# Lone variance sums of a linear-attention encoder as two one-pass products of rounded squares and remainders, on eight Trainium2 cores

## The chip, the cores and the metric

The program runs on the eight cores of one Trainium2 chip. Each core takes one of eight batches (1024 tokens of 128 features) and computes all of it; the cores exchange nothing. The time is device microseconds of the slowest core. A core has five engines that run side by side and wait for one another by semaphores: PE (TensorE, products), VectorE (DVE in the profile), ScalarE (ACT), GpSimd (POOL), and SyncE (SP), which here only starts transfers.

## The reference

An encoder of four layers, between two normalizations, and a gated network behind it:

```python
def _encoder_layer(x, Wq, bq, ...):
    h = _layernorm(x, ln1_s, ln1_b)
    q, k, v = h @ Wq + bq, h @ Wk + bk, h @ Wv + bv     # 16 heads of 8
    attn = _linear_attention(q, k, v)                   # elu(q) + 1, elu(k) + 1
    x = x + (attn @ Wo + bo)
    h = _layernorm(x, ln2_s, ln2_b)
    h = jax.nn.relu(h @ W1 + b1) @ W2 + b2
    return x + h
...
x = x + _layernorm(encoder(_layernorm(x)))              # 4 layers, T 1024, D 128
h = silu((x @ w1.T) * s1) * ((x @ w2.T) * s2)           # ternary weights, 512 wide
h = gelu((h @ h1.T) * s); h = gelu((h @ h2.T) * s)
x = x + _layernorm((h @ w3.T) * s)
```

Every normalization subtracts the mean over the 128 features and divides by the root of the variance plus 1e-5. All arrays are float32.

## The kernel before

The residual xc lies in SBUF with the features on the partitions and the 1024 tokens in the free dimension, cut into four segments of 256 tokens (s = 0 to 3). It is kept centred (the mean over features is taken out of the weights that write to it), so a normalization needs the variance alone. There are eight of them in the encoder, j = 0 to 7: j = 2l ahead of attention in layer l, j = 2l + 1 ahead of its feed-forward part; the final one (S) goes another way.

A product of PE in float32 takes several passes. Where the kernel wants one pass for a product it writes an operand as a rounded high part in the type float32r (hhi, whi, ahi) and the remainder (hlo, wlo, alo), and adds three one-pass products. Variance sums are not split: the squares sq are float32 and the product with a matrix of ones (pe_var, line 593) is exact, two records in the profile.

The steps of one normalization, segment by segment: ScalarE (act_square, line 454) or GpSimd (pool_square, line 516) squares the residual; PE sums the squares over the features into a PSUM bank (line 593); ScalarE takes ln (line 460) and exp (line 465) of it in place; VectorE multiplies the residual by it twice, once into the rounded hhi (dve_hi, line 324) and once in full into hf (dve_full, line 334; for the last segment of an even j into PSUM, line 331); GpSimd subtracts the two into hlo (lo, line 341; VectorE does that for the last segment of an even j, from PSUM). PE then has its products: in attention kv_hi and kv_lo (lines 607, 608, 616) by segment, keys and values into one bank, and q_hi and q_lo (632, 633, 639) by half; in the feed-forward part w1_hi (699, 700) and w1_lo (708), then the second matrix (622 to 624). Behind the keys ScalarE and VectorE form kp and qp (lines 351, 357), and PE sums over the tokens (pe_kvsum, line 649).

The order of every engine's work is written out by hand in its block; an engine takes its instructions in that order and stops at a wait. Between two layers ("the boundary") the second matrix of a layer still writes segments 2 and 3 of the residual (dve_add_ffn, line 399) while the normalization j = 2l of the next layer already runs for segments 0 and 1. There PE has: sums of segments 0 and 1, products of the last segment, sum of segment 2, kv_hi of segments 0 and 1, kv_lo of segment 0, sum of segment 3, and so on. A lone sum is one that stands by itself between one-pass products: segment 2 and segment 3 of an even j, segment 3 of an odd j.

The weights of the gated network (fw, 11 slots of 512 columns) are split in idle stretches of the encoder: act_f_hi (line 509) the high halves, pool_f_lo (line 545) the low ones, and dve_low_max (line 406) takes the largest low half, which says at the end whether these weights are exact in the high half. They are ternary, so it is zero, and the program takes the branch without the low halves.

## Time and profile before

| | |
|---|---|
| time, median of 3 runs | 181.2 us (181.16 to 181.77) |
| profiled execution, slowest core (5): first to last instruction | 179.6 us |
| spans of the eight cores | 178.4 to 179.6 us |
| PE busy | 168.3 us (94%) |
| VectorE busy | 138.1 us (77%) |
| ScalarE busy | 128.9 us (72%) |
| GpSimd busy | 79.7 us (44%) |
| chain that ended last | PE 77%, VectorE 8%, ScalarE 7% of the span |
| exact sums (line 593) on the chain | 8% of the span |

The time of the profiled execution itself is not printed on the page; its span stands 1.6 us under the median of the timed runs. Products on PE overlap, so a record of a one-pass product of 256 columns lasts 0.28 us while the next starts 0.12 behind it: busy time of PE is not the sum of its slots, and the chain of waits, which cuts them at their ends, is the better view of what a product takes. PE's granted clock is at its full level (2.4 GHz) through the encoder.

### The profile page before, as it was taken

Reading aid. Unit: us, or ns where it says so; the run is one execution under the profiler, and the core shown is the slowest. Engines: PE = TensorE matmul, PEld = TensorE weight load, DVE = VectorE, ACT = ScalarE, POOL = GpSimd, SP = SyncE. Lnnn points to the kernel's source line nnn. Section 1 sums busy time; section 2 is a strip of 40 time slices with the busy share of each in tenths; the row PEclk is TensorE's granted clock in tenths of the full one; section 3 lists DMA queues with packets and bytes.
Section 4 is the critical chain, followed back from the end, with each engine's and each line's share of the span. In section 5 each row is a group of like instructions: output and inputs, shape, how many; then the busy total and the mean of one; then the engine's idle time right before and its main releaser. Section 6 shows DMA issues by size and latency. Waiting matters only on the chain.

```text
span 179.6 us, 3155 instructions; the slowest of 8 cores (178.4 to 179.6 us)
## 1 busy us (share of the span) xinstructions
PE 168.3 (94%) x986; PEld 143.7 (80%) x986; DVE 138.1 (77%) x348; ACT 128.9 (72%) x326; POOL 79.7 (44%) x110
## 2 busy tenths in 40 slices
PE   7698999999999999999999999999699799999990
PEld 7587878989787989887989875999678488888890
DVE  6675978787888798988898978898699474665374
ACT  2365867787797786887786877657883299999663
POOL 2364084776674777674727653501167220000030
PEclk9999999999999999999999999999999999999999
DMA  5899805000006000000000000000000000000002
GB/s 97 254 287 327 302 0 177 1 4 0 2 0 175 5 0 0 0 5 0 0 0 4 0 0 0 2 4 0 5 0 0 0 0 4 0 0 0 0 25 97
DMA packets 2905, 7.98 MB, mean 44 GB/s; under 512 B 452, under 2 KB 1220, under 8 KB 2760
## 3 DMA queue, kind: packets, MB, share of 16 engines
q1 hardware_dynamic: 2744, 7.75, 14.3%
q8 instruction: 9, 0.15, 0.3%
q14 instruction: 8, 0.07, 0.1%
q10 hardware_dynamic: 144, 0.02, 0.1%
HBM read 7.25 MB, written 0.52 MB: 43 GB/s over the span
## 4 chain that ended last, share of the span: by engine, by line
PE 77%; DVE 8%; ACT 7%; DMA 3%; issue 2%; POOL 1%; DVEq 0%; ACTq 0%; POOLq 0%
PE bank L910 9%; PE bank L915 9%; PE bank L593 8%; PE bank L699 4%; PE bank L649 4%; PE bank L700 4%; PE bank L708 4%; PE bank L677 4%; PE bank L622 4%; PE bank L624 4%; PE bank L623 4%; PE bank L581 4%; PE bank L658 3%; DMA vec<-vecs 3%; PE bank L616 2%
## 5 line engine op out<-in xcount | busy, mean ns | idle before, releaser
L341 POOL TENSOR_TENSOR hlo<-hf,hhi 127x256 fp32r<-127x256 f32 x28 | 20.5, 740 | 12.2 <-DVE hf L334 11.2
L460 ACT ACTIVATE bank<-bank 128x256 f32<-128x256 f32 x32 | 11.7, 365 | 12.5 <-PE bank L593 12.1
L529 POOL TENSOR_TENSOR wlo<-wall,whi 128x512 fp32r<-128x512 f32 (+1 forms) x12 | 14.3, 1196 | 13.6 <-ACT whi L439 13.6
L393 DVE SCALAR_TENSOR_TENSOR alo<-bank,ahi 128x512 fp32r<-128x512 f32 x32 | 19.7, 680 | 0.1
L324 DVE TENSOR_TENSOR hhi<-xc,bank 127x256 fp32r<-127x256 f32 x32 | 13.4, 418 | 7.7 <-ACT bank L465 7.4
L593 PE MATMUL bank<-sq,ones 128*128 128x256 f32 x64 | 18.8, 396 | 0.5 <-ACT sq L454 0.4
L502 ACT ACTIVATE ahi<-bank 128x512 fp32r<-128x512 f32 x32 | 16.5, 605 | 3.6 <-PE bank L708 3.6
L699 PE MATMUL bank<-hhi,whi 128*128 128x256 f32 x64 | 17.2, 304 | 0.1
L622 PE MATMUL bank<-ahi,whi 128*128 128x256 f32 (+1 forms) x52 | 16.6, 318 | 0.0
L624 PE MATMUL bank<-alo,whi 128*128 128x256 f32 (+1 forms) x52 | 15.9, 306 | 0.0
L623 PE MATMUL bank<-ahi,wlo 128*128 128x256 f32 (+1 forms) x52 | 15.9, 306 | 0.0
L700 PE MATMUL bank<-hhi,wlo 128*128 128x256 f32 x64 | 15.7, 282 | 0.0
L454 ACT ACTIVATE sq<-xc 128x256 f32<-128x256 f32 x27 | 10.9, 414 | 6.6 <-DVE xc L399 2.9
L516 POOL TENSOR_TENSOR sq<-xc 128x256 f32<-128x256 f32 x9 | 5.5, 612 | 21.0 <-DVE xc L399 9.1
L915 PE MATMUL bank<-alo,fhi 128*128 128x512 f32 (+1 forms) x44 | 14.2, 374 | 0.1
L910 PE MATMUL bank<-ahi,fhi 128*128 128x512 f32 (+1 forms) x44 | 14.2, 374 | 0.0
L545 POOL TENSOR_TENSOR flo<-fw,fhi 128x512 fp32r<-128x512 f32 x11 | 13.9, 1280 | 0.0
L593 PEld LDWEIGHTS bank<-sq,ones 128*128 128x128 f32 x64 | 10.3, 189 | 3.7 <-ACT sq L454 2.4
L699 PEld LDWEIGHTS bank<-hhi,whi 128*128 128x128 f32 x64 | 12.1, 188 | 1.4 <-DVE hf L334 0.8
L910 PE MATMUL bank<-ghi,fhi 128*128 128x512 f32 (+1 forms) x36 | 12.8, 370 | 0.0
L915 PE MATMUL bank<-glo,fhi 128*128 128x512 f32 (+1 forms) x36 | 12.7, 367 | 0.0
L465 ACT ACTIVATE bank<-bank 128x256 f32<-128x256 f32 x32 | 11.9, 373 | 0.7
(165 smaller groups left out, 500.2 us busy)
## 6 DMA issues: line engine op xcount, KB each, us to landing
fw<-fpack SPq DMA_DIRECT2D x1, 2816.0 KB, 16.2
wall<-wpack SPq DMA_DIRECT2D x3, 448.0 KB, 3.9
wall<-wpack SPq DMA_DIRECT2D x4, 320.0 KB, 6.6
xt<-x SPq DMA_DIRECT2D x2, 256.0 KB, 5.4
emb<-embed SPq DMA_DIRECT2D x2, 256.0 KB, 5.5
out<-ob SPq DMA_DIRECT2D x4, 128.0 KB, 1.9
wall<-wpack SPq DMA_DIRECT2D x1, 256.0 KB, 8.1
wall<-wpack SPq DMA_DIRECT2D x1, 192.0 KB, 5.5
```

Of the source, the lines that this page charges most:

```text
L341: engine.tensor_tensor(feats(hlo)[:, seg(s)], product, feats(hhi)[:, seg(s)], ALU.subtract).then_inc(lo_done[s], 1)
L393: dve.scalar_tensor_tensor(alo[:, m, tile(t)], bank(4 * t + m), 0.0, ahi[:, m, tile(t)], ALU.max, ALU.subtract).then_inc(rlo_done, 1)
L502: act.activation(ahi[:, m, tile(t)], bank(4 * t + m), ACT.Relu).then_inc(rhi_done, 1)
L529: pool.tensor_tensor(wlo[:, l % 2, cols], wall[:, l % 2, cols], whi[:, l % 2, cols], ALU.subtract).then_inc(done, 1)
L593: pe.matmul(rstd(j, s), ones[:, :], sq[:, seg(s)], start=True, stop=True).then_inc(var_done, 1)
L622: pe.matmul(out_ap, lhi, rhi, start=start, stop=False)
L623: pe.matmul(out_ap, llo, rhi, start=False, stop=False)
L624: return pe.matmul(out_ap, lhi, rlo, start=False, stop=stop)
L699: pe.matmul(o, whi[:, l % 2, w1_cols(m)], hhi[:, seg(s)], start=s % SPT == 0, stop=False)
L700: pe.matmul(o, wlo[:, l % 2, w1_cols(m)], hhi[:, seg(s)], start=False, stop=False)
L910: pe.matmul(out_ap, fhi[:, w], xh, start=start, stop=False)
L915: return pe.matmul(out_ap, fhi[:, w], xl, start=False, stop=stop)
```

## The change

For the lone sums of j > 0 the squares are now made twice: exact on GpSimd (sq), and rounded on ScalarE (sqh, float32r). VectorE subtracts them (sql), and PE sums sqh and sql with a float32r matrix of ones, in two one-pass products into one bank. That is segment 3 for j = 1 to 7 and segment 2 for j = 2, 4, 6: ten sums. sqh and sql hold half a row (512 columns), so segment 2 and segment 3 have a place each.

The helper functions (new):

```diff
+        def split_squares(j, s):
+
+            return s == SEGS - 1 and j > 0 or s == SPT and j > 0 and j % 2 == 0
...
+        def dve_square_lo(j, s):
+
+            dve = nc.vector
+            n = splits_before(j, s) + 1
+            dve.wait_ge(sqh_done, n)
+            dve.wait_ge(sq_done[s], j + 1)
+            dve.tensor_tensor(sql[:, part(s)], sq[:, seg(s)], sqh[:, part(s)], ALU.subtract).then_inc(sql_done, 1)
...
+        def act_square_hi(j, s):
+            act = nc.scalar
+            act.wait_ge(x_ready[s], j + 1)
+            after(act, var_done, SEGS * (j - 1) + s + 1)
+            act.activation(sqh[:, part(s)], xc[:, seg(s)], ACT.Square).then_inc(sqh_done, 1)
...
-            pe.matmul(rstd(j, s), ones[:, :], sq[:, seg(s)], start=True, stop=True).then_inc(var_done, 1)
+            if split_squares(j, s):
+                pe.wait_ge(sql_done, splits_before(j, s) + 1)
...
+                pe.matmul(rstd(j, s), ones_r[:, :], sqh[:, part(s)], start=True, stop=False)
+                pe.matmul(rstd(j, s), ones_r[:, :], sql[:, part(s)], start=False, stop=True).then_inc(var_done, 1)
```

The engines' order. At a boundary ScalarE's squares become sqh in the same places; in the middle stages (odd j), where GpSimd squares segment 3 already, ScalarE has one square more:

```diff
@@ ScalarE @@
                     act_ln_var(n, 1)
+                    act_square_hi(n, 3)
                     act_rstd(n, 1)
...
-                        act_square(n + 1, 2)
+                        act_square_hi(n + 1, 2)
@@ VectorE, middle stage @@
                     for s in range(SEGS):
                         dve_hi(2 * l + 1, s)
                         dve_full(2 * l + 1, s)
+                        if s == 0:
+                            dve_square_lo(2 * l + 1, 3)
@@ GpSimd @@
                     pool_centre(l)
...
+                    pool_f_lo(new[:2])
                     pool_w2_lo(l)
...
                         pool_w1_lo(l + 1)
-                        pool_f_lo(f_slots(l)[:2])
+                        pool_square(2 * l + 2, 2)
```

The rest of the moves show in the engines' queues. VectorE at the boundary in front of layer 2, before: xc<-bank4 and xc<-bank5 are the adds of segments 2 and 3, bank1, bank2, bank4 and bank6 the scales of segments 0 to 3.

```order
L399 SCALAR_TENSOR_TENSOR xc<-bank4,cent,xc 128x256
L308 TENSOR_REDUCE rsum<-wall 128x5
L324 TENSOR_TENSOR hhi<-xc,bank1 127x256
L334 TENSOR_TENSOR hf<-xc,bank1 127x256
L324 TENSOR_TENSOR hhi<-xc,bank2 127x256
L399 SCALAR_TENSOR_TENSOR xc<-bank5,cent,xc 128x256
L334 TENSOR_TENSOR hf<-xc,bank2 127x256
L406 TENSOR_REDUCE lomax<-flo 128x1
L324 TENSOR_TENSOR hhi<-xc,bank4 127x256
L334 TENSOR_TENSOR hf<-xc,bank4 127x256
L406 TENSOR_REDUCE lomax<-flo 128x1
L324 TENSOR_TENSOR hhi<-xc,bank6 127x256
```

With the change:

```order
L418 SCALAR_TENSOR_TENSOR xc<-bank4,cent,xc 128x256
L319 TENSOR_REDUCE rsum<-wall 128x5
L360 TENSOR_TENSOR sql<-sq,sqh 128x256
L335 TENSOR_TENSOR hhi<-xc,bank1 127x256
L345 TENSOR_TENSOR hf<-xc,bank1 127x256
L418 SCALAR_TENSOR_TENSOR xc<-bank5,cent,xc 128x256
L335 TENSOR_TENSOR hhi<-xc,bank2 127x256
L345 TENSOR_TENSOR hf<-xc,bank2 127x256
L360 TENSOR_TENSOR sql<-sq,sqh 128x256
L335 TENSOR_TENSOR hhi<-xc,bank4 127x256
L345 TENSOR_TENSOR hf<-xc,bank4 127x256
L425 TENSOR_REDUCE lomax<-flo 128x1 x2
```

The two remainders (sql) are new, the add of segment 3 stands ahead of hi of segment 1 and not behind it, and both low_max come behind hf of segment 2.

GpSimd at the same boundary, before: wlo is a low half of the layer's weights, flo of the ternary ones; the operation on wall is the centring.

```order
L529 TENSOR_TENSOR wlo<-wall,whi 128x512
L545 TENSOR_TENSOR flo<-fw,fhi 128x512 x2
L341 TENSOR_TENSOR hlo<-hf,hhi 127x256 x3
L521 TENSOR_SCALAR rsum<-rsum 128x5
L524 TENSOR_TENSOR wall<-wall,rsum 128x640
L529 TENSOR_TENSOR wlo<-wall,whi 128x512
L545 TENSOR_TENSOR flo<-fw,fhi 128x512 x2
```

With the change:

```order
L554 TENSOR_TENSOR wlo<-wall,whi 128x512
L541 TENSOR_TENSOR sq<-xc 128x256
L352 TENSOR_TENSOR hlo<-hf,hhi 127x256
L541 TENSOR_TENSOR sq<-xc 128x256
L352 TENSOR_TENSOR hlo<-hf,hhi 127x256 x2
L546 TENSOR_SCALAR rsum<-rsum 128x5
L549 TENSOR_TENSOR wall<-wall,rsum 128x640
L570 TENSOR_TENSOR flo<-fw,fhi 128x512 x2
L554 TENSOR_TENSOR wlo<-wall,whi 128x512
```

Two squares are new, one behind the low part of segment 0, and two flo come behind the centring and no longer ahead of the low parts.

PE at the same boundary, from kv_lo of segment 0 on, before: bank6 takes the sum of segment 3, bank1 the first half of q, bank0 and bank7 keys and values of segments 1 and 2.

```order
L616 MATMUL bank3<-whi,hlo 128x256 x2
L593 MATMUL bank6<-sq,ones 128x256
L616 MATMUL bank0<-whi,hlo 128x256 x2
L607 MATMUL bank7<-whi,hhi 128x256
L608 MATMUL bank7<-wlo,hhi 128x256
...
L632 MATMUL bank1<-hhi,whi 128x512
L633 MATMUL bank1<-hhi,wlo 128x512
L639 MATMUL bank1<-hlo,whi 128x512
L616 MATMUL bank7<-whi,hlo 128x256 x2
```

With the change:

```order
L648 MATMUL bank3<-whi,hlo 128x256 x2
L664 MATMUL bank1<-hhi,whi 128x512
L665 MATMUL bank1<-hhi,wlo 128x512
L622 MATMUL bank6<-sqh,ones_r 128x256
L623 MATMUL bank6<-sql,ones_r 128x256
L648 MATMUL bank0<-whi,hlo 128x256 x2
L671 MATMUL bank1<-hlo,whi 128x512
L639 MATMUL bank7<-whi,hhi 128x256
L640 MATMUL bank7<-wlo,hhi 128x256
...
L648 MATMUL bank7<-whi,hlo 128x256 x2
```

q_hi (bank1<-hhi) stands ahead of the sum of segment 3, which is now two products, and q_lo (bank1<-hlo) ahead of kv_hi of segment 2.

A matrix of ones in float32r is set by GpSimd at the program's start (ones_r). Transfers and SP's queue are as before.

## Rows read from the trace of the kernel before

**Rows 1.** the page's first part: engine busy us (share of the span) xinstructions
```profile
PE 168.3 (94%) x986; PEld 143.7 (80%) x986; DVE 138.1 (77%) x348; ACT 128.9 (72%) x326; POOL 79.7 (44%) x110
```

**Rows 2.** chain of waits, 66 to 78 us: start us, us, engine, tile, line, records
```profile
70.63 0.43 PE bank L593 x2
...
71.06 0.12 PE bank L607
...
72.24 0.43 PE bank L593 x2
...
75.86 1.91 PE bank L649 x16
```

**Rows 3.** VectorE's timeline, 67.5 to 78.8: start us, us, line, operation [idle before <-who ended it]
```profile
68.39 0.48 DVE L399 SCALAR_TENSOR_TENSOR xc<-bank,cent,xc 128x256 f32<-128x256 f32 x1 [0.49 <-PE bank L624]
...
69.82 0.42 DVE L324 TENSOR_TENSOR hhi<-xc,bank 127x256 fp32r<-127x256 f32 x1 [0.21 <-ACT bank L465]
...
70.49 0.42 DVE L324 TENSOR_TENSOR hhi<-xc,bank 127x256 fp32r<-127x256 f32 x1
...
70.82 0.48 DVE L399 SCALAR_TENSOR_TENSOR xc<-bank,cent,xc 128x256 f32<-128x256 f32 x1
...
71.55 0.68 DVE L406 TENSOR_REDUCE lomax<-flo 128x1 f32<-128x512 f32 x1
...
73.68 0.42 DVE L324 TENSOR_TENSOR hhi<-xc,bank 127x256 fp32r<-127x256 f32 x1 [0.20 <-ACT bank L465]
...
76.14 0.74 DVE L351 SCALAR_TENSOR_TENSOR kp<-kp,bank 128x256 f32<-128x256 f32 x2
```

**Rows 4.** chain of waits over the whole span, the longest pieces
```profile
44.91 0.74 POOL hlo L341
...
45.70 0.50 PE bank L616 x2
...
49.00 1.79 PE bank L649 x16
...
59.01 0.43 PE bank L593 x2
```

**Rows 5.** lines by form: VectorE at line 1057; busy us, mean ns of one, idle before
```profile
L1057 DVE TENSOR_TENSOR alo<-g,ahi 128x256 fp32r<-128x256 f32 x2 | 0.9, 426 | 1.0 <-ACT g L1052 1.0
```

**Rows 6.** GpSimd's timeline, 54 to 62 (middle stage of layer 1)
```profile
56.26 0.61 POOL L516 TENSOR_TENSOR sq<-xc 128x256 f32<-128x256 f32 x1 [1.99 <-PE bank L593]
...
57.27 0.61 POOL L516 TENSOR_TENSOR sq<-xc 128x256 f32<-128x256 f32 x1 [0.39 <-DVE xc L386]
...
57.99 2.27 POOL L341 TENSOR_TENSOR hlo<-hf,hhi 127x256 fp32r<-127x256 f32 x3
```

**Rows 7.** GpSimd's timeline, 67.5 to 78.8 (boundary in front of layer 2)
```profile
70.71 0.73 POOL L341 TENSOR_TENSOR hlo<-hf,hhi 127x256 fp32r<-127x256 f32 x1 [0.75 <-DVE hf L334]
...
71.77 0.73 POOL L341 TENSOR_TENSOR hlo<-hf,hhi 127x256 fp32r<-127x256 f32 x1 [0.33 <-DVE hf L334]
...
77.39 1.28 POOL L529 TENSOR_TENSOR wlo<-wall,whi 128x512 fp32r<-128x512 f32 x1 [2.08 <-ACT whi L439]
```

**Rows 8.** VectorE's timeline, 133 to 137.5 (gated network)
```profile
135.61 0.82 DVE L974 TENSOR_TENSOR alo<-g,ahi 128x512 fp32r<-128x512 f32 x1
...
136.87 0.68 DVE L974 TENSOR_TENSOR alo<-g,ahi 128x512 fp32r<-128x512 f32 x1
```

**Rows 9.** GpSimd's timeline, 130 to 141
```profile
133.31 2.56 POOL L974 TENSOR_TENSOR alo<-g,ahi 128x512 fp32r<-128x512 f32 x2 [1.04 <-ACT ahi L969]
```

**Rows 10.** line 779 on GpSimd: duration ns min/median/max, first and last start us, forms
```profile
L779 POOL TENSOR_TENSOR ru<-mvu,eps x2: 196/424/653, 131.3 to 135.8; 128x2 f32<-128x2 f32 x2
```

**Rows 11.** ScalarE's timeline, 67.5 to 78.8
```profile
72.71 0.37 ACT L460 ACTIVATE bank<-bank 128x256 f32<-128x256 f32 x1 [0.65 <-PE bank L593]
...
73.25 0.40 ACT L465 ACTIVATE bank<-bank 128x256 f32<-128x256 f32 x1
```

**Rows 12.** VectorE's timeline, 40.5 to 49.5 (boundary in front of layer 1)
```profile
46.47 0.42 DVE L324 TENSOR_TENSOR hhi<-xc,bank 127x256 fp32r<-127x256 f32 x1 [0.44 <-ACT bank L465]
```

More of the change, by code:

```diff
@@ L88, in encoder_ffn @@
         sq, hf = sb("sq", [P, T]), sb("hf", [P, T])
+        sqh, sql = sb("sqh", [P, NT], F32R), sb("sql", [P, NT], F32R)
+        ones_r = sb("ones_r", [P, P], F32R)
         hhi, hlo = sb("hhi", [P, T], F32R), sb("hlo", [P, T], F32R)
@@ L145, in encoder_ffn @@
         var_done, ln_done, rstd_done = sems("var_done ln_done rstd_done")
+        sqh_done, sql_done, ones_r_set = sems("sqh_done sql_done ones_r_set")
         hi_done = sem("hi_done")
@@ L207, in rstd, with splits_before @@
             return bank(VAR[j % 2][s])[:, 0:SEG]
+        def split_squares(j, s):
+            return s == SEGS - 1 and j > 0 or s == SPT and j > 0 and j % 2 == 0
+        def splits_before(j, s):
+            return sum(split_squares(i, k) for i in range(j + 1) for k in range(SEGS) if (i, k) < (j, s))
         def on_psum(j, s):
@@ L592, in pe_var @@
                 pe.wait_ge(hf_done[0], j + 1)
-            pe.matmul(rstd(j, s), ones[:, :], sq[:, seg(s)], start=True, stop=True).then_inc(var_done, 1)
+            if split_squares(j, s):
+                pe.wait_ge(sql_done, splits_before(j, s) + 1)
+                if j == 1:
+                    pe.wait_ge(ones_r_set, 1)
+                pe.matmul(rstd(j, s), ones_r[:, :], sqh[:, part(s)], start=True, stop=False)
+                pe.matmul(rstd(j, s), ones_r[:, :], sql[:, part(s)], start=False, stop=True).then_inc(var_done, 1)
+            else:
+                pe.matmul(rstd(j, s), ones[:, :], sq[:, seg(s)], start=True, stop=True).then_inc(var_done, 1)
         def pe_kv_hi(l, s):
@@ L1214, in _ @@
                 pool.memset(v[:, :, D:D + 2], 1.0).then_inc(v_set, 1)
+                pool.memset(ones_r[:, :].bitcast(F32), 1.0).then_inc(ones_r_set, 1)
                 pool.memset(half_neg[:, :], -0.5)
@@ L1224, in _ @@
                     lo(pool, 2 * l, 0)
+                    if l > 0:
+                        pool_square(2 * l, 3)
                     lo(pool, 2 * l, 1)
@@ L1277, in _ @@
                     act_ln_var(2 * l, 2)
-                    act_square(2 * l, 3)
+                    if l == 0:
+                        act_square(0, 3)
+                    else:
+                        act_square_hi(2 * l, 3)
                     act_rstd(2 * l, 2)
@@ L1403, in _ @@
                         dve_row_sums(l)
+                        dve_square_lo(2 * l, 2)
                         dve_hi(2 * l, 0)
                         dve_full(2 * l, 0)
+                        dve_add_ffn(l - 1, 3)
                         dve_hi(2 * l, 1)
-                        dve_add_ffn(l - 1, 3)
                         dve_full(2 * l, 1)
-                        dve_low_max(old[2:3])
+                        dve_square_lo(2 * l, 3)
                     else:
@@ L1418, in _ @@
                     dve_full(2 * l, 2)
-                    dve_low_max(old[3:])
+                    dve_low_max(old[2:])
                     if l == 1:
@@ L1544, in _ @@
                     pe_kv_lo(l, 0)
+                    if l > 0:
+                        pe_q_hi(l, 0)
                     pe_var(2 * l, 3)
@@ L1548, in _ @@
                         pe_q_hi(0, 0)
-                        pe_q_lo(0, 0)
+                    pe_q_lo(l, 0)
+                    if l == 0:
                         pe_fold(0, 1)
                     pe_kv_hi(l, 2)
-                    if l > 0:
-                        pe_q_hi(l, 0)
-                        pe_q_lo(l, 0)
                     pe_kv_lo(l, 2)
```

## The prediction

> **What bounds the kernel now.** I read the page's engine table first, then the chain of waits through one layer boundary, then the timelines of VectorE, ScalarE and GpSimd beside it. PE is busy for 94% of the span, VectorE for 77% [rows 1]. In the encoder the chain is nearly all PE: at the boundary in front of layer 2 each piece starts where the last ended. The exact sums are its dear pieces: 0.43 us for one lone sum (two records), while a one-pass product of 256 columns takes 0.12 [rows 2]. So a lone sum as two one-pass products should give back 0.43 - 2 x 0.12 = 0.19 us, and there are ten of them (segment 3 of seven normalizations, segment 2 of three). That is a gain only where PE is what is waited for. VectorE's timeline shows how much room there is: between its row sums and the last key it stops for 0.21 and 0.20 us only, both for ScalarE [rows 3]. Both engines are nearly full there, and the change hands work from one to the other.
>
> How I reckon: in the chain a piece of PE starts when the last one ends, or 0.31 us after its operand is there: GpSimd's remainder ends at 44.91 + 0.74 = 45.65, the two 0.12 products behind it at 46.20, so 0.55 - 0.24 [rows 4]. VectorE's operations, in a queue, start 0.08 or 0.09 before the one ahead ends: hi lasts 0.42 and the next starts 0.33 later [rows 3]. The new remainder, 256 columns with both inputs in SBUF, has a twin at line 1057: 0.43 us [rows 5], so 0.34 in a queue.
>
> **The four middle stages (j odd, segment 3).** Layer 1's: VectorE's remainder needs GpSimd's square, over at 57.27 + 0.61 = 57.88 [rows 6], and so runs from 57.91 to 58.34. hi of segment 1 is queued behind it, from 58.25 to 58.67, and can feed PE at 58.98; exp of segment 1, behind ScalarE's extra square, is over by then. The remainder can feed PE at 58.65. The sum stands at 59.01 [rows 4] and now ends at 59.25 and not 59.44: both operands are in time. What PE waits for later, hf of segment 3, hangs on that same sum and moves with it. So -0.19 in each, four times: -0.76 us.
>
> **The three boundaries (j even), on the clock of the one in front of layer 2.** Both lone sums get cheaper by 0.19, but three things are put in their way.
> 1. The remainder of segment 2 waits for GpSimd's square. The residual is there at 68.39 + 0.48 = 68.87 [rows 3], the square takes its 0.61 after some 0.1, so VectorE has the remainder at 69.60 and hi of segment 0 at 69.94, not 69.82 [rows 3]. PE has its sum at 70.63 as before, and through with it at 70.87: here it gains.
> 2. VectorE's last add now stands ahead of hi of segment 1. That add waits for PE's product that ends at 70.63 and starts at about 70.67, so hi of segment 1 runs from 71.07 to 71.49, where it was over at 70.91 [rows 3]. PE wants it at 71.34 (70.87 and four pieces) and has it at 71.49 + 0.31 = 71.80: a hole of 0.46, which eats both gains.
> 3. The remainder of segment 3 waits for GpSimd's second square, and that is queued behind the low part hlo of segment 0 (70.71 to 71.44 before [rows 7], 0.14 later now). The square runs from about 71.55 to 72.16; VectorE is free at 71.73 and can begin at 72.19. The sum hangs on it, and behind it in VectorE's queue stand hi and hf of segment 2, two low_max and hi of segment 3; behind the sum in PE's queue all products of segments 1 to 3 that are left.
>
> Now a price that the encoder of before doesn't show. GpSimd's next low part (segment 1) has its inputs by then, and GpSimd goes from one operation to the next without a gap (three in 2.27 us [rows 6]). So from 72.13 to 72.87 it is inside an operation that reads two tensors of SBUF (0.73 us [rows 7]), just when VectorE wants to begin one that does the same. In the encoder of before no operation of VectorE reads two tensors of SBUF. In the tail some do: a remainder of 512 columns lasts 0.82 us when it starts while GpSimd is still at one of its own, against 0.68 for the next [rows 8]. GpSimd's ended at 133.31 + 2.56 = 135.87 [rows 9], VectorE's 0.56 later, so but for 0.12 its whole length came after. And GpSimd's tiny add takes 0.65 beside that operation, 0.20 otherwise [rows 10]. From below: no wait, the remainder ends at 72.62. From above: it waits for the whole of GpSimd's operation and ends at 72.87 + 0.43 - 0.12 = 73.18. I take the upper end: both kinds of row show a wait to the other's end, and GpSimd is first by 0.06.
>
> The Trainium skill's page "SBUF — State Buffer", section "Who interferes with whom", says it more sharply: a VectorE instruction with two SBUF inputs and a GpSimd instruction that reads SBUF have one pair of ports between them, and the first holds it for its whole instruction. The rows here show only the tail of such a wait on VectorE's side. By the 0.14 us of that row alone each boundary would cost little more than the first rival says; by the page's rule it costs what the forecast says. It is the rule that speaks most against this change.
>
> From there: the sum is PE's at 73.18 + 0.31 = 73.49 to 73.73 (before 72.24 to 72.67 [rows 2]). ln starts 0.04 after it, exp 0.54 after ln for 0.40 [rows 11], so hi of segment 3 could start at 74.74. VectorE itself: hi of segment 2 at 73.09, hf at 73.42, both low_max from 73.75 (0.68 less 0.09 each; one of them stood ahead of hi of segment 2 before [rows 3]), free at 74.93. Before, hi of segment 3 started at 73.68 [rows 3]: +1.25 us. From there VectorE runs without a stop to its third key, 76.14 [rows 3], and the end of the key sums, 75.86 + 1.91 = 77.77 [rows 2], follows that key by 1.63, so all of the 1.25 reaches the chain. Layer 3 has the same two low_max: +1.25. Layer 1 has none: 74.74 less 27.21 (73.68 there is 46.47 here [rows 12]) is 47.53; the third key 2.46 later, the end of the sums 1.63 after that, 51.62, against 49.00 + 1.79 = 50.79 [rows 4]: +0.83. PE's gains are inside these three figures.
>
> **What costs nothing.** GpSimd's two low halves of ternary weights go from ahead of the boundary to behind the centring: about 2.5 us into an idle stretch of 2.08 [rows 7]. What is left over, some 0.5, is taken by the idle 1.99 ahead of the middle stage's squares [rows 6]; without that cover those squares would be late by it. ones_r is set while GpSimd waits for the first load. SP's queue and the transfers stay. q_hi, moved ahead of segment 3's sum, fills part of PE's wait and is missing behind it.
>
> **Sum.** The profiled execution's span is 179.6 us and the median of the runs 181.2, so 1.6 lies around the span; I leave that alone. 1.25 + 1.25 + 0.83 - 0.76 = +2.57 us: span 182.2, time 183.8.
>
> **Rivals.**
> - No wait between VectorE and GpSimd, or VectorE first. The remainder ends at 72.62, the sum stands from 72.98 to 73.22 behind q_hi, hi of segment 3 starts at 74.39 in layers 2 and 3 (behind two low_max), at 74.22 by this clock in layer 1: +0.71, +0.71, +0.31, less 0.76, +0.97: 182.2. For it: VectorE's own row shows 0.14 of wait only. Against: GpSimd's row.
> - The same wait in the middle stages. There VectorE asks at 57.91, GpSimd's low part of segment 0 starts at 57.99 [rows 6]. If GpSimd is first, the remainder ends near 59.03 and hi of segment 1 at 59.36; PE loses 0.47 instead of gaining 0.19, four times: 183.8 + 4 x 0.66 = 186.4. Against: VectorE's lead of 0.08.
> - Faster: PE's slots decide everywhere. Place: the ten sums; price 10 x 0.19 = 1.9, so 179.3. It decides if at the boundaries the remainder of segment 3 is done by 72.2, so that PE comes to its sum without a hole. For: PE's 94%. Against: VectorE alone, back to back from 69.60, has nine operations (3.09) and two low_max (1.18) to do and reaches hi of segment 3 at 73.87, later than before. With that alone, layers 2 and 3 at +0.19 and layer 1 at -0.38, the time is 180.4 (half-way).
> - Neutral, every stage filling its own holes: 181.2.
>
> **How the numbers follow.** Forecast 0.54, no wait 0.18, wait in the middle stages too 0.08, half-way 0.10, PE's slots 0.07, neutral 0.03. 0.5%, 0.9 us, is about what a measurement of this kernel can tell from no change. Faster (under 180.3): 0.07 and half of half-way, 0.12. Within: the other half, neutral, half of the no-wait case (182.2 is on the border), a little of the forecast, 0.19. Slower: 0.69. Leaving out 186.4, 179.3 and half of half-way, 0.20, the range is 180.4 to 184.8; the forecast's own ends (183.4 and 184.2, the waiting remainder 0.13 shorter or longer three times) lie inside.
>
> **What would show it.** In the changed profile: lone sums as pairs of 0.12 pieces; VectorE's remainder of 0.43 in the middle stages and of about 1.0 at the boundaries, there ending 0.3 after GpSimd's low part of segment 1; a hole of PE of about 0.46 ahead of the key products of segment 1, ended by VectorE's hi; hi of segment 3 later by 1.2 against the boundary's first sums. I am wrong if the boundaries' second remainder lasts 0.43 too, if PE shows no hole there, or if the middle stages lose.

## The result

The changed kernel takes 184.78 us (median; 184.57 to 184.82) where the kernel before takes 181.2: the ratio is 1.0166, 95% interval 1.011 to 1.0223. One further run had a die at a lower granted clock (198.78 us) and is not used here. The profiled execution of the changed kernel took 184.82 us; its slowest core, core 2, has a span of 183.1 us, against 179.6 before.

The page of the changed kernel, busy time of the engines and the shares of the chain that ended last [rows 1]:

```profile
PE 169.8 (93%) x986; PEld 143.7 (78%) x986; DVE 142.5 (78%) x358; ACT 129.9 (71%) x330; POOL 84.5 (46%) x117
...
PE 70%; DVE 11%; ACT 7%; issue 3%; POOL 3%; DMA 3%; DVEq 0%; POOLq 0%; ACTq 0%
```

PE's share of the chain falls from 77% to 70%, VectorE's rises from 8% to 11%, and GpSimd's and that of gaps between engines ("issue") from 1% and 2% to 3% each. PE has as many records as before (986); what is new is that it waits.

Where the time went shows in the key sums, which come once in each layer's attention and stand on the chain of both kernels. The chain of the changed kernel, the four pieces with 16 products (start, us, engine, tile, line):

```profile
21.61 2.14 PE bank L681 x16
...
49.83 1.95 PE bank L681 x16
...
78.04 1.93 PE bank L681 x16
...
106.22 1.96 PE bank L681 x16
```

And the first and the last of the chain before (the two between are in [rows 2, 4]):

```profile
21.44 2.13 PE bank L649 x16
...
102.83 1.92 PE bank L649 x16
```

From end to end these are 27.22, 26.98 and 26.98 us before and 28.03, 28.19 and 28.21 after. Each of the three stretches holds one middle stage and one boundary; the fourth middle stage lies behind the last key sums. I call such a stretch a layer and use it as the ruler from here on. Each row below is the median over the eight cores in one profiled execution; nearly all cores lie within 0.03 us of it, where whole times scatter by several tenths:

| kernel | layer 1 | layer 2 | layer 3 | sum against before | time, ratio to before (95%) |
|---|---|---|---|---|---|
| before | 27.22 | 26.97 | 26.97 | | |
| changed | 28.05 | 28.17 | 28.18 | +3.24 | 1.0166 (1.011 to 1.0223) |
| middle stages alone | 26.89 | 26.90 | 26.89 | -0.48 | 0.9989 (0.9968 to 1.001) |
| boundaries alone | 28.07 | 28.24 | 28.25 | +3.40 | 1.0159 (1.0111 to 1.0207) |
| low halves alone | 27.04 | 26.97 | 26.98 | -0.17 | 0.9967 (0.9941 to 0.9993) |
| one operand from SBUF | 27.62 | 27.74 | 27.75 | +1.95 | 1.0074 (1.0041 to 1.0107) |
| VectorE first | 27.60 | 27.73 | 27.73 | +1.90 | 1.0104 (1.0064 to 1.0144) |
| reduction back | 28.04 | 28.06 | 28.03 | +2.97 | 1.0149 (1.0061 to 1.0236) |
| add back | 28.06 | 28.17 | 28.17 | +3.24 | not compared |
| all three back | 27.59 | 27.59 | 27.61 | +1.63 | 1.0093 (1.0061 to 1.0126) |
| that, third segment alone split | 27.33 | 27.33 | 27.33 | +0.83 | 1.0039 (1.0014 to 1.0065) |
| that, fourth segment alone split | 27.40 | 27.43 | 27.40 | +1.07 | 1.0052 (1.0007 to 1.0098) |
| middle stages, remainder and pair later | 27.73 | 27.73 | 27.73 | +2.03 | 1.0105 (1.0056 to 1.0155) |
| the same with the low halves moved | 27.73 | 27.73 | 27.72 | +2.02 | 1.0088 (1.0051 to 1.0124) |

The other kernels were timed beside runs of the kernel before on their own chips, with medians of 181.9 to 182.6 us, so the ratios count and not the times. What lies ahead of the first key sums differs from core to core by more than an effect here (their ends range from 22.2 to 23.7 us in the changed kernel, up to 25.2 in others).

**The boundary in front of layer 2.** The chain of the changed kernel, in order of time:

```profile
71.53 0.12 PE bank L622
71.65 0.13 PE bank L623
...
71.85 0.73 POOL hlo L352
72.58 0.58 POOL sq L541
...
73.25 0.06 DVE sql L360
...
73.59 0.46 issue
74.05 0.41 DVE hhi L335
...
74.79 1.19 DVE lomax L425 x2
75.97 0.34 DVE hhi L335
...
76.36 0.38 PE bank L639
```

Before, these were PE's pieces end to end [rows 2]. Now PE's sum of the third segment (two pieces of 0.12 and 0.13) is followed by GpSimd's low half, its square, VectorE's remainder and VectorE's queue up to hi of the fourth segment. "0.06" and the gap of 0.46 behind it are one operation; VectorE's timeline shows it whole (start us, us, line, operation [idle before, and who ended it]) [rows 3]:

```profile
70.61 0.42 DVE L360 TENSOR_TENSOR sql<-sq,sqh 128x256 fp32r<-128x256 f32 x1
...
72.01 0.41 DVE L335 TENSOR_TENSOR hhi<-xc,bank 127x256 fp32r<-127x256 f32 x1
...
73.25 0.87 DVE L360 TENSOR_TENSOR sql<-sq,sqh 128x256 fp32r<-128x256 f32 x1 [0.50 <-POOL sq L541]
...
75.90 0.40 DVE L335 TENSOR_TENSOR hhi<-xc,bank 127x256 fp32r<-127x256 f32 x1
```

GpSimd's timeline beside it [rows 7]:

```profile
72.53 0.62 POOL L541 TENSOR_TENSOR sq<-xc 128x256 f32<-128x256 f32 x1
73.10 0.75 POOL L352 TENSOR_TENSOR hlo<-hf,hhi 127x256 fp32r<-127x256 f32 x1
...
77.18 2.53 POOL L570 TENSOR_TENSOR flo<-fw,fhi 128x512 fp32r<-128x512 f32 x2
79.66 1.28 POOL L554 TENSOR_TENSOR wlo<-wall,whi 128x512 fp32r<-128x512 f32 x1
```

The remainder of the third segment takes 0.42. That of the fourth waits 0.50 for GpSimd's square and then takes 0.87: GpSimd's low half began 0.15 ahead of it, ended at 73.85, and the remainder ended 0.27 behind that. From hi of the fourth segment to the end of the key sums it is 4.07 us, as before (4.09), so all of the delay reaches the chain. At the other two boundaries the second remainder takes 0.87 and 0.88.

The Trainium skill's page "SBUF — State Buffer", section "Who interferes with whom", states that a VectorE instruction with two SBUF inputs contends with a GpSimd instruction that reads SBUF, and that the pair of ports which the two engines share is an exclusive lock. The trace agrees in kind: 0.45 us more than the 0.42 of the same operation elsewhere, with an end tied to GpSimd's. That end is 0.27 behind GpSimd's, so not all of the remainder's own 0.42 came after GpSimd's operation.

### The profile page after: what moved, and what is told of

The parts are those of the page before. It is cut to its first block, busy times and chain, and to the rows that moved or that the text cites. A ratio compares the mean times of both kernels' runs of the same rounds, so it can differ in the third digit from the quotient of the medians.

```text
span 183.1 us, 3203 instructions; the slowest of 8 cores (181.4 to 183.1 us)
## 1 busy us (share of the span) xinstructions
PE 169.8 (93%) x986; PEld 143.7 (78%) x986; DVE 142.5 (78%) x358; ACT 129.9 (71%) x330; POOL 84.5 (46%) x117
## 4 chain that ended last, share of the span: by engine, by line
PE 70%; DVE 11%; ACT 7%; issue 3%; POOL 3%; DMA 3%; DVEq 0%; POOLq 0%; ACTq 0%
PE bank L942 9%; PE bank L947 9%; PE bank L625 6%; PE bank L740 4%; PE bank L681 4%; PE bank L731 4%; PE bank L732 4%; PE bank L709 4%; PE bank L654 4%; PE bank L656 4%; PE bank L655 4%; PE bank L690 3%; DMA vec<-vecs 3%; PE bank L606 3%; POOL hlo L352 1%
## 5 line engine op out<-in xcount | busy, mean ns | idle before, releaser
L352 POOL TENSOR_TENSOR hlo<-hf,hhi 127x256 fp32r<-127x256 f32 x28 | 21.8, 783 | 12.8 <-DVE hf L345 9.7
L541 POOL TENSOR_TENSOR sq<-xc 128x256 f32<-128x256 f32 x15 | 9.2, 616 | 25.4 <-DVE xc L418 13.8
L731 PE MATMUL bank<-hhi,whi 128*128 128x256 f32 x64 | 16.3, 291 | 0.1
L625 PE MATMUL bank<-sq,ones 128*128 128x256 f32 x44 | 12.9, 404 | 0.5 <-ACT sq L473 0.4
L473 ACT ACTIVATE sq<-xc 128x256 f32<-128x256 f32 x21 | 8.4, 414 | 6.5 <-DVE xc L418 2.9
L732 PEld LDWEIGHTS bank<-hhi,wlo 128*128 128x128 f32 x64 | 12.0, 188 | 0.2
```

Of the source, the lines that this page charges most:

```text
L352: engine.tensor_tensor(feats(hlo)[:, seg(s)], product, feats(hhi)[:, seg(s)], ALU.subtract).then_inc(lo_done[s], 1)
L625: pe.matmul(rstd(j, s), ones[:, :], sq[:, seg(s)], start=True, stop=True).then_inc(var_done, 1)
L731: pe.matmul(o, whi[:, l % 2, w1_cols(m)], hhi[:, seg(s)], start=s % SPT == 0, stop=False)
L732: pe.matmul(o, wlo[:, l % 2, w1_cols(m)], hhi[:, seg(s)], start=False, stop=False)
```

## The experiments

### Which part of the change costs

Middle stages alone: the kernel before with the split in the middle stages and nowhere else. The edit is shown against the changed kernel, and the engines' orders at the boundaries are those of before.

```diff
         def split_squares(j, s):
-            return s == SEGS - 1 and j > 0 or s == SPT and j > 0 and j % 2 == 0
+            return s == SEGS - 1 and j % 2 == 1
```

> The kernel before, with the split of the lone sum in the four middle stages alone (the last segment of the odd rows of norms); the boundaries between layers and the low halves stay as they were. Theory, from the changed kernel's trace: each split saves 0.43 - 2 x 0.12 = 0.19 us of TensorE, and most of it is given back because VectorE's remainder (0.42) lies on GpSimd's first low half (1.02 instead of 0.74), so that w1_lo of the second half waits (1.08 instead of 0.93); the key sums of the changed kernel moved by -0.07, -0.09, -0.08 and +0.09 over the four, -0.15 in all: 181.0 us. Rival, the forecast's own term: -0.19 each, -0.76 in all, 180.4 us. Second rival: the wait of the remainder costs as much as the boundary's, +0.66 each, 183.8 us.

Boundaries alone: the changed kernel without the split of the middle stages (the remainder and ScalarE's extra square there are left out too).

```diff
-            return s == SEGS - 1 and j > 0 or s == SPT and j > 0 and j % 2 == 0
+            return s >= SPT and j > 0 and j % 2 == 0
```

> The changed kernel, with the float32 product kept in the four middle stages, so that only the boundaries in front of layers 1, 2 and 3 have the split (both lone sums of each) together with all the moved lines. Theory, from the changed kernel's trace: the boundaries cost +0.91, +1.29 and +1.32, so 181.2 + 3.5 = 184.7 us, the same as the whole change within 0.3 us. Rival, if the middle stages carried part of the loss: below 184.0 us. The forecast's terms alone (+0.83, +1.25, +1.25) give 184.5 us.

Low halves alone: the kernel before with one line moved.

```diff
                     pool_centre(l)
...
+                    pool_f_lo(new[:2])
                     pool_w2_lo(l)
...
                         pool_w1_lo(l + 1)
-                        pool_f_lo(f_slots(l)[:2])
```

> The kernel before, with nothing but GpSimd's two low halves of the ternary weights moved behind the centring; the lone sums stay float32. Theory: the operation of 2.53 us fits into GpSimd's idle time at its new place, as in the changed kernel's trace where the square behind it still had 2.04 us in hand: 181.2 us, within 0.3. Rival: the operation now lies on something that TensorE waits for, which would be part of the +3.6: 182.0 us or more. Second rival: GpSimd's squares at the boundary come earlier and the stage gains: 180.5 us.

The boundaries carry all of the loss: +0.85, +1.27 and +1.28, together 3.40. The middle stages gain 0.07 and 0.08 in layers 2 and 3, near the theory put on record for this run and not the forecast's 0.19, and the fourth (behind the last key sums) shows no gain (70.54 us from there to PE's last product against 70.48, medians over the cores). The low halves cost nothing; behind the centring they last their 2.53 us, the low half of the weights follows at once (above), and no layer is longer for it.

One number was not expected: layer 1 becomes shorter by 0.18 with the low halves moved and by 0.33 with the middle stages split, and 0.25 of the latter is not the split, as layers 2 and 3 show. In the trace of the kernel before, on core 4, VectorE's hf and GpSimd's low half of it at the boundary in front of layer 1:

```profile
42.76 0.41 DVE L334 TENSOR_TENSOR hf<-xc,bank 127x256 f32<-127x256 f32 x1
...
43.67 1.71 POOL L341 TENSOR_TENSOR hlo<-hf,hhi 127x256 fp32r<-127x256 f32 x2 [0.68 <-DVE hf L334]
```

and with the low halves moved:

```profile
42.88 0.41 DVE L334 TENSOR_TENSOR hf<-xc,bank 127x256 f32<-127x256 f32 x1
...
43.43 0.73 POOL L341 TENSOR_TENSOR hlo<-hf,hhi 127x256 fp32r<-127x256 f32 x1 [0.33 <-DVE hf L334]
```

Before, GpSimd begins 0.50 us after its input is there, with the move 0.14. The same delay is gone in the run with the middle stages alone, in which GpSimd's queue at that place is as before, so the low halves are not its cause. What it is stays open; no run was made on it. All eight cores of the kernel before have it, so the +0.85 of layer 1 is measured against a layer that holds some 0.25 of delay.

### The wait between VectorE and GpSimd

One operand from SBUF: the changed kernel, but the second input of the remainder comes from a PSUM bank that nobody writes then. It leaves out the subtraction of the rounded square, so it computes another sum; the order, the waits and the number of operations are kept.

```diff
-            dve.tensor_tensor(sql[:, part(s)], sq[:, seg(s)], sqh[:, part(s)], ALU.subtract).then_inc(sql_done, 1)
+            still = bank(4)[:, 0:SEG] if s == SPT else rstd(j, 0) if j % 2 else rstd(j, 1)
+            dve.scalar_tensor_tensor(sql[:, part(s)], still, 0.0, sq[:, seg(s)], ALU.mult, ALU.add).then_inc(sql_done, 1)
```

> The changed kernel, with the remainder of the square made by an operation that reads one tensor from SBUF and one from a quiet PSUM bank (zero times that bank plus the square) and not two from SBUF; order, waits and number of operations are the changed kernel's. Left out is the subtraction of the rounded square, so the sum is of another quantity. Theory (VectorE's remainder and GpSimd's low halves block each other over SBUF): the remainder takes about 0.43 us at every place, also at the three where it took 0.87, GpSimd's first low half 0.74 in the middle stages and not 1.02; the middle stages gain up to 0.19 each (-0.3 to -0.76), the boundaries cost +0.71, +0.71 and +0.31 and not +3.5: 182.0 to 182.6 us. Rival (the wait for GpSimd's square, not the shared reading, makes the loss): the remainder's duration does not matter or does not shrink, 184.5 to 184.8 us.

VectorE first: the changed kernel with GpSimd's low half of the second segment behind the fourth segment's remainder.

```diff
                         pool_square(2 * l, 3)
+                        pool.wait_ge(sql_done, splits_before(2 * l, 3) + 1)
                     lo(pool, 2 * l, 1)
```

> The changed kernel, in which GpSimd's low half of the second segment at the boundaries waits for VectorE's remainder of the fourth, so that the remainder goes first. Theory (a boundary is late because the sum of the fourth segment is late, and the shared reading is 0.43 of it): the remainder takes 0.43 there and not 0.87, the sum comes 0.43 earlier, and the time from one layer's key sums to the next falls by 0.43 in each of the three layers, as with the remainder that reads one tensor from SBUF: from 28.05, 28.17, 28.18 to 27.62, 27.74, 27.75 us; about 183.5 us in all. Rival: the low half, now 0.45 later, is what TensorE waits for next, and the loss stays (28.0 to 28.2).

The remainder with one operand from SBUF (operation and count; min, median and maximum in ns; first and last start):

```profile
L361 DVE SCALAR_TENSOR_TENSOR sql<-bank,sq x10: 424/425/427, 30.7 to 113.9; 128x256 fp32r<-128x256 f32 x10
```

The same view of the two-operand form, with VectorE first:

```profile
L360 DVE TENSOR_TENSOR sql<-sq,sqh x10: 424/426/428, 29.7 to 112.8; 128x256 fp32r<-128x256 f32 x10
```

GpSimd's timeline there, its second and third low half behind the remainder:

```profile
72.12 1.46 POOL L352 TENSOR_TENSOR hlo<-hf,hhi 127x256 fp32r<-127x256 f32 x2 [0.61 <-DVE sql L360]
```

All ten remainders take 0.43, and each layer falls by 0.43 to 0.45 in both kernels, though one keeps GpSimd's order and the other turns it. So the long remainder is the shared reading of the two engines and not the operation or its place, and the whole of its 0.45 was on the chain. But 1.9 of the 3.24 remain. The expectation for one operand (0.71, 0.71 and 0.31 at the boundaries, less up to 0.19 for each middle stage, so 1.16 or more in three layers) counted that rest too low: the shared reading is 1.3 of the 3.24 and not most of it. The middle stages, where it is gone too, gained nothing more: the layers are no shorter than with VectorE first, which leaves the middle stages as they were (more below).

### The rest of the boundary

Reduction back: the reduction of the third slot stands ahead of the remainder again (the two moved lines with dve_low_max below). Add back: hi of the second segment stands ahead of the add again (the moved line with dve_add_ffn), which is to take away the hole that the forecast saw on PE. All three back: both, with VectorE first.

```diff
-                        dve_add_ffn(l - 1, 3)
                         dve_hi(2 * l, 1)
+                        dve_add_ffn(l - 1, 3)
                         dve_full(2 * l, 1)
+                        dve_low_max(old[2:3])
                         dve_square_lo(2 * l, 3)
...
-                    dve_low_max(old[2:])
+                    dve_low_max(old[3:])
```

> The changed kernel with the reduction over the third slot's low halves back ahead of the fourth segment's remainder, where VectorE waits 0.50 us. Rival A (VectorE's queue between the first and the last hi sets the boundary): 0.6 us of VectorE's work goes into idle time, -0.5 to -0.6 at the boundaries in front of layers 2 and 3, none in front of layer 1: 28.05, 27.6, 27.6 us between key sums. Theory (the late sum sets it: remainder, pair, ScalarE's two operations, hi of the fourth segment): ScalarE ends its second operation 0.17 ahead of the last hi, so no more than -0.2: 28.05, 28.0, 28.0.

> The changed kernel with hi of the second segment back ahead of the add of the fourth on VectorE. [...] Theory: the add and so the square and the remainder of the fourth segment come 0.34 later, and as GpSimd is busy with the low half of the first segment until about then, the sum comes 0 to 0.3 later: between key sums 28.05 to 28.35, 28.2 to 28.5, no gain although the hole is gone. Rival (the hole is part of the loss): -0.3 to -0.46 in each of the three layers.

> The changed kernel with all three turned back at the boundaries: VectorE's remainder goes first, the reduction stands ahead of it, and hi of the second segment stands ahead of the add. Theory: the boundaries keep what the longer way to the sum costs (GpSimd's square 0.61 behind its low half and VectorE's remainder 0.43, in place of one square of ScalarE), about half of the loss: 27.5 to 27.8 us between key sums, 183 us, slower than the kernel before in any case. Rival (order and contention were all of the loss): 26.9 to 27.1, 181 us or below.

VectorE's timeline with the reduction back:

```profile
72.48 0.68 DVE L425 TENSOR_REDUCE lomax<-flo 128x1 f32<-128x512 f32 x1
73.08 0.85 DVE L360 TENSOR_TENSOR sql<-sq,sqh 128x256 fp32r<-128x256 f32 x1
...
75.56 0.42 DVE L335 TENSOR_TENSOR hhi<-xc,bank 127x256 fp32r<-127x256 f32 x1 [0.37 <-ACT bank L490]
```

0.60 us of VectorE's queue went into its idle time, and hi of the fourth segment now stops for ScalarE's exp: 0.11 and 0.15 gained in layers 2 and 3, nothing in layer 1. VectorE's queue is not what sets the boundary; the fourth segment's sum is, and VectorE was only just behind it.

The changed kernel's PE timeline has a hole ahead of the second segment's products, and a second one ahead of the fourth segment's sum:

```profile
72.47 0.38 PE L639 MATMUL bank<-whi,hhi 128*128 128x256 f32 x1 [0.23 <-DVE hhi L335]
...
74.27 0.36 PE L622 MATMUL bank<-sqh,ones_r 128*128 128x256 f32 x1 [0.36 <-DVE sql L360]
```

PE's timeline with the add back, the same two places:

```profile
71.41 0.38 PE L639 MATMUL bank<-whi,hhi 128*128 128x256 f32 x1
...
73.59 0.36 PE L622 MATMUL bank<-sqh,ones_r 128*128 128x256 f32 x1 [0.67 <-DVE sql L360]
```

The first wait is gone, the second is 0.31 longer, and the layers are unchanged: here the hole ahead of a later wait on the same engine is not a cost of its own.

With all three back 1.63 are left. Two more kernels take the split out for one of the two segments, starting from that one:

```diff
-            return s == SEGS - 1 and j > 0 or s == SPT and j > 0 and j % 2 == 0
+            return s == SEGS - 1 and j % 2 == 1 or s == SPT and j > 0 and j % 2 == 0
...
-                        act_square_hi(2 * l, 3)
+                        act_square(2 * l, 3)
...
-                        pool_square(2 * l, 3)
...
-                        dve_square_lo(2 * l, 3)
```

> The changed kernel with the three turned back (remainder first, reduction ahead, hi ahead of the add) and the fourth segment's sum at the boundaries made as before the change: ScalarE's square and one float32 product; the third segment keeps the split. What was left there was 27.59, 27.59, 27.61 us between key sums against 27.22, 26.97, 26.97 before. Theory (the rest is the longer way to the fourth segment's sum: GpSimd's square behind a low half and VectorE's remainder in place of ScalarE's square): it goes but for the 0.12 by which the third segment's remainder delays the first hi: 27.0 to 27.1 us, 181.2 us in all. Rival (the split of the third segment, or the order on TensorE that the change brought, carries half of it): 27.3 to 27.4.

The other keeps the split of the fourth segment and gives the third its ScalarE square and its float32 product back.

> The same with the third segment's sum at the boundaries made as before the change and the split in the fourth alone. Theory: 27.59 less 0.12, 27.45 to 27.5 us between key sums, 183.0 us in all. Rival (the third segment's split carries half of what is left): 27.2 to 27.3, 182.3 us.

The fourth segment's split is worth 0.27 in each layer (27.60 to 27.33) and the third's 0.19 (27.60 to 27.41). The theory, that the fourth's longer way to its sum is nearly all, fails: it had 27.0 to 27.1 for the first kernel, and the rival's 27.3 to 27.4 came. The second kernel's 27.40 to 27.43 lies between its theory and its rival. In the kernel with the third segment alone split, ScalarE makes the fourth's square:

```profile
70.20 0.42 ACT L473 ACTIVATE sq<-xc 128x256 f32<-128x256 f32 x1 [0.24 <-DVE xc L418]
```

PE's timeline beside it, the second q product and the float32 sum:

```profile
70.94 0.39 PE L665 MATMUL bank<-hhi,wlo 128*128 128x512 f32 x1
71.18 0.59 PE L625 MATMUL bank<-sq,ones 128*128 128x256 f32 x2
```

The square is there at 70.62, and the sum starts at 71.18, behind the two q products (0.23 each) that the change moved ahead of it. In the changed kernel they fill part of PE's wait; here they are what the sum waits for, and 0.44 of the 27.33 (against 26.89 with the middle stages alone) is about their length. That is read from the trace: no run had them in their old place, so how that 0.44 is shared between them and the third segment's split stays open.

### The middle stages

The changed kernel's middle stage of layer 1, the remainder in VectorE's timeline:

```profile
58.98 0.42 DVE L360 TENSOR_TENSOR sql<-sq,sqh 128x256 fp32r<-128x256 f32 x1
```

GpSimd's low halves beside it:

```profile
58.99 1.02 POOL L352 TENSOR_TENSOR hlo<-hf,hhi 127x256 fp32r<-127x256 f32 x1
60.21 1.44 POOL L352 TENSOR_TENSOR hlo<-hf,hhi 127x256 fp32r<-127x256 f32 x2 [0.21 <-DVE hf L345]
```

PE's pair, and its low products of the first tile:

```profile
59.85 0.28 PE L622 MATMUL bank<-sqh,ones_r 128*128 128x256 f32 x1
59.97 0.28 PE L623 MATMUL bank<-sql,ones_r 128*128 128x256 f32 x1
...
61.09 1.17 PE L740 MATMUL bank<-hlo,whi 128*128 128x512 f32 x4
```

Here VectorE is first by 0.01 and GpSimd is held: its low half takes 1.02 and not 0.74. PE's pair stands in its slots without a stop. But GpSimd's second low half waits for hf of the second segment and ends at about 60.93 (half of 1.44), and PE's low products start 0.16 after that and take 1.17. In the kernel before, GpSimd's low halves ran without a gap [rows 6] and those products without a stop:

```profile
60.23 1.09 PE L708 MATMUL bank<-hlo,whi 128*128 128x512 f32 x4
```

On the chain, before and with the change, they are:

```profile
60.39 0.93 PE bank L708 x4
```

```profile
61.18 1.08 PE bank L740 x4
```

So 0.15 of the 0.19 that the pair saves goes back there.

Is it the held low half, or VectorE's queue, in which hi and hf of the second segment stand behind the remainder? GpSimd in the kernel with one operand from SBUF:

```profile
58.37 0.74 POOL L352 TENSOR_TENSOR hlo<-hf,hhi 127x256 fp32r<-127x256 f32 x1
59.59 1.43 POOL L352 TENSOR_TENSOR hlo<-hf,hhi 127x256 fp32r<-127x256 f32 x2 [0.49 <-DVE hf L345]
```

The first low half is not held (0.74), and the second starts 1.22 after it, as in the changed kernel (60.21 - 58.99 = 1.22): GpSimd waits 0.49 for VectorE in place of 0.21. PE's low products take 1.16, as long as in the changed kernel:

```profile
60.48 1.16 PE L741 MATMUL bank<-hlo,whi 128*128 128x512 f32 x4
```

So it is VectorE's queue. Two more kernels start from the middle stages alone. The first has the remainder behind hf of the second segment and the pair behind the second segment's products; the second has the low halves of the ternary weights moved as well:

```diff
-                        if s == 0:
+                        if s == 1:
                             dve_square_lo(2 * l + 1, 3)
...
-                    pe_var(n, 3)
                     pe_w1_hi(l, 1)
+                    pe_var(n, 3)
                     pe_w1_lo(l, 0)
```

> The kernel before with the split in the four middle stages alone, but VectorE's remainder stands behind hi and full of the second segment (before: behind those of the first), and the pair of products behind the hi products of the second segment (before: ahead of them). Theory (the middle stages gave back their gain because the remainder delays hi of the second segment on VectorE, so GpSimd's low half of it, so the low products of the first tile): those products are no longer late, and each stage keeps its 0.19: 26.78 us between key sums where the split in the old place had 26.89 and the kernel before 26.97; 0.4 us below the split in the old place in all. Rival A (the shared reading of VectorE and GpSimd gave it back): the remainder now lies on GpSimd's second low half in the same way, and the pitch stays at 26.89. Rival B (the pair stands later, so ScalarE's operations and hi of the fourth segment become late): 27.0 or more.

> The same with GpSimd's two low halves of the ternary weights moved behind the centring as well, the second part of the change. Theory: 26.78 us between the key sums of the later layers, as without the move; the move alone was worth 0.18 in the first layer (27.04 for 27.22) and nothing in the others, and the split in the middle stage alone was worth 0.33 there, so that the two together give between 26.78 and 26.6 in the first layer; 180.2 to 180.5 us where the kernel before has 181.2. Rival: the move is worth nothing beside the split, both kernels equal within 0.1.

PE's timeline in the first of them, low products and the third segment's first product:

```profile
59.51 1.09 PE L740 MATMUL bank<-hlo,whi 128*128 128x512 f32 x4
61.32 0.39 PE L731 MATMUL bank<-hhi,whi 128*128 128x256 f32 x1 [0.71 <-DVE hf L345]
```

VectorE's timeline there, hi of the fourth segment:

```profile
60.51 0.42 DVE L335 TENSOR_TENSOR hhi<-xc,bank 127x256 fp32r<-127x256 f32 x1 [1.15 <-ACT bank L490]
```

The low products of the first tile take 1.09 again and follow the pair directly, so that link is as the theory has it. But rival B holds: the third segment's products wait for hf of the fourth, which hangs on the pair, and PE stands 0.71; each layer is 27.73, 0.84 above the split in its old place. The theory's 26.78 did not come in either kernel. The pair stands between two waits: earlier, its operand delays GpSimd; later, the fourth segment's scale is late. Moving the low halves as well changes nothing here, as that run's rival had it.

No kernel with the split is clearly better than the one before: the middle stages alone are 0.48 shorter by the layers, 0.25 of which is the open delay in layer 1, and their ratio of 0.9989 (0.9968 to 1.001) cannot be told from 1. The only interval below 1 is that of the low halves alone, without any split (0.9967, 0.9941 to 0.9993); by the layers they gain 0.17, all of it the open delay.

## Why the prediction came out as it did

The forecast of 183.8 us was 1.0 below the 184.78 measured. For the three layers its terms make 3.33 - 3 x 0.19 = 2.76, and 3.24 came: 0.41 of the difference is the middle stages, 0.07 the boundaries. The fourth middle stage, 0.05 longer to PE's last product and not 0.19 shorter, makes 0.24 more; the last 0.3 lie ahead of the first key sums and around the span, where cores differ by more than that.

- **The three boundaries: right in path and sum, the sum in part by luck.** Forecast +0.83, +1.25 and +1.25, together 3.33; the boundaries alone measured +0.85, +1.27 and +1.28, together 3.40. The chain runs where it was drawn: GpSimd's low half, square, remainder, VectorE's queue, hi of the fourth segment.
- **The wait between VectorE and GpSimd: right in kind, a little large.** Taken at the upper end, the remainder was to end 0.56 later than without it and 0.31 behind GpSimd's operation; it ended 0.27 behind, and turning the order gave back 0.45 in each layer. Most of the difference is GpSimd's lead, 0.15 and not 0.06; the rest of GpSimd's operation at VectorE's start was 0.60, so 0.15 of it was not lost, where the forecast's row had 0.12.
- **The boundary without the wait: a little small.** The first rival had +0.71, +0.71 and +0.31. With VectorE first, and 0.08 added for the middle stage in each layer, it is +0.84, +0.84 and +0.46. The term that was too small is the way to the remainder: it starts 1.72 behind PE's sum of the third segment (71.53 to 73.25), where the forecast had 1.56 (70.63 to 72.19). These two misses, some 0.1 each, cancel in the sum, and that is luck.
- **The hole on PE: there, and free.** The forecast had 0.46. In the trace the product starts at 72.47 where the slots before it would put it at 72.09 (71.97 and 0.12), and its record is 0.10 longer than the others: 0.48. The granted clock is 1.00 in that stretch, so the longer record is not a slower clock. Taking the wait away changed no layer, as the forecast had it inside the figures above.
- **The middle stages: the step that failed.** "Both operands are in time" was true for the sum; "-0.19 in each" was not. The forecast followed hf of the fourth segment and not hf of the second, which stands with its hi in VectorE's queue right behind the remainder and feeds GpSimd's low half, on which PE's low products wait (1.08 on the chain in place of 0.93). The split of the middle stages gained 0.07 and 0.08 in layers 2 and 3 by itself, 0.16 in three layers on top of the boundaries (28.07, 28.24, 28.25 to 28.05, 28.17, 28.18), and nothing in the fourth, where the term was 0.76 for the four.
- **What costs nothing: right for the low halves.** GpSimd takes them behind the centring without a delay that a layer shows. The remark on q_hi holds too, and is more than a remark once the sum is early: the two products then stand in its way.
- **The rivals.** "No wait" and "half-way" fall with the boundaries' second remainder (0.87 and 0.88, begun after a wait of 0.50), "PE's slots" and "neutral" with PE's wait of 0.36 ahead of the fourth segment's sum; "the same wait in the middle stages" falls because VectorE was first there by 0.01 us, a narrower lead than the 0.08 that spoke against it.

## What to carry to other kernels

When a change hands an engine one operation more, follow what stands behind it in that engine's queue to whoever waits for it, and not only the new operation's own result: here the sum was on time and the next segment's low half was not. An operation that reads two tensors from SBUF on VectorE should stand where GpSimd is not inside one that does the same, or take one input from PSUM; here whichever started second paid, and in the middle stages 0.01 us decided which. Measure such a change by a repeated landmark on the chain, which here showed 0.02 us where whole times showed half a per cent.

## What the runs showed of the hardware

The wait goes both ways. With GpSimd ahead by 0.15 us, VectorE's remainder of 256 columns took 0.87 and not 0.42; with VectorE ahead by 0.01, GpSimd's low half took 1.02 and not 0.74, 0.28 more. With one of VectorE's two inputs in PSUM neither was longer (0.43 and 0.74).
